# A general path moved to the end of each engine's program, and one group of matmuls moved forward

## The chip, the cores and the metric

The program runs on the 8 cores of one Trainium2 chip. Each core computes 256 of the 2048 tokens; the cores do not talk to each other. The metric is the device time of the slowest core in microseconds. The three runs shown of the kernel before took 302.0, 323.64 and 300.29 us, median 302.0; the profiled execution took 301.74 us.

## The reference, cut to what matters

```python
x = L0_attn_x                                    # 1 x 2048 x 512
h = layernorm(x) * (1 + ca) + sa                 # sa .. gb: rows of silu(c) @ wmod
# mixer: 32 heads of 64, a state of 64 x 64 per head
x_t, z_t, b_t, c_t, a_log = split(h @ W_in.T)
decay = exp(-exp(a_log))
def step(states, inp):                           # over the 2048 tokens
    states = states * dec[:, :, None, None] + xt[..., None] * bt[:, :, None, :]
    yt = einsum('bhpn,bhn->bhp', states, ct) + xt * D
y = layernorm(y * silu(z_t)) * gamma + beta
x = x + ga * (y @ W_out.T)
h = layernorm(x) * (1 + cb) + sb
x = x + gb * (gelu(h @ proj1.T + proj1_bias) @ proj2.T + proj2_bias)
```

## The kernel before, in words

Each core takes its own 256 tokens and the 128 before them (the halo). The state that enters the own tokens is computed from the halo alone. That is exact as long as the decay over the halo is zero in float32; if it is not, all earlier tokens are needed. So each core computes a flag (`carry_flag`, L852, raised by `flag_ready`). The functions `carried()` of SP, ACT, DVE and PE hold the general path over 13 earlier chunks of 128 tokens. Each of these engines loads the flag into a register and enters `carried()` by an `If`; with these inputs the flag is zero. POOL has no such branch. In the kernel before, the instructions of `carried()` stand in each engine's program where the `If` stands: between `step(None, 0)` and the paired passes on SP and PE, and within `step(None, 0)` on ACT and DVE (`earlier()`, ahead of `e_cum` on ACT and of the first `dec` arguments, L938, on DVE).

The engines run written-out instruction streams, ordered by hand and tied by semaphores. The mixer is a loop over 16 pairs of heads. `step(cur, nxt)` is one pass: it finishes pair `cur` and projects pair `nxt`. `step(None, 0)` comes first, then 15 paired passes, then `step(15, None)`. In a paired pass PE does, in order:

- transposes of x and b into tokens (L1224, L1225) and the scores b x c (L1234);
- the B projection of `nxt`: 12 matmuls of split float32 weights (L1106 to L1108);
- dstate, L1247: what halo and first chunk add to the state;
- the X projection of `nxt`;
- state times `c_dec`, L1268, after waits for `state_step` (DVE), `cdec_ready` (POOL) and `mixed_ready` (DVE);
- the C projection of `nxt`;
- `dec` times `x_tok`, L1277, which ends the sum in bank 4 and raises `y_psum`;
- the halo projection and the Z projection of `nxt`;
- the output product of `cur` (L1304 to L1311), after waits for `y_hi` (ACT) and `y_lo` (DVE).

`dec` is the decay between two tokens of a chunk. DVE forms its argument from rows of cumulated decay (L938), ACT takes the exponential, and DVE multiplies it with the scores (L893, `mixed_ready`). The rows come by DMA through a scratch tensor in DRAM (`load_cums`, L338 and L339), broadcast to all partitions. In a pass DVE goes through: `b_tok` (L888), the mix (L893), `wg_sum`, the four state steps (L914), `wb_sum`, the arguments of `nxt` (L938), `out_low` (L869), `y_raw` (L951, L955), `y_lo` (L960), the halo by token, `gate` (L968, after ACT's tanh) and a step of the late modulation rows. In passes 4 to 7 it also forms the gate row.

Weights come in blocks of 1 MB on SP's queue, two blocks deep. Block m + 2 is loaded once block m is split into a high part (ACT, L509) and a low part (POOL, L434). After the mixer follow the layer norm and the MLP over 16 groups of the hidden layer, and at the end DVE adds the last rows (L1093, L1098) and SP stores them (L410).

## Time and profile before

| | us |
|---|---|
| runs shown | 302.0, 323.64, 300.29 |
| profiled execution, its own time | 301.74 |
| span of core 4, the slowest | 299.9 |
| spans of the eight cores | 293.4 to 299.9 |
| PE busy on core 4 | 276.2 (92%) |
| DVE busy | 239.6 (80%) |
| ACT busy | 142.2 (47%) |
| POOL busy | 163.6 (55%) |
| moved by DMA | 44.13 MB, mean 147 GB/s |

A span goes from a core's first to its last instruction. PE's busy time is the time in which a matmul was under way; matmuls are pipelined, so the distance between the starts of two of them is the better measure of what one costs. Idle time before an instruction is shown in brackets, with what released it; "issue" there means that the engine waited for nothing that the profile shows. Of the DMA queues, "hardware_dynamic" carries data and "instruction" carries code to the engines.

### The profile page before, as it was taken

The numbers are of one execution on the slowest core, as the hardware profiler recorded it, in microseconds if no ns is written. First come the engines' busy times: TensorE is split into PE (matmuls) and PEld (weight loads), VectorE is DVE, ScalarE is ACT, GpSimd is POOL, SyncE is SP. The second block draws the span as 40 slices with busy tenths as digits, with TensorE's granted clock in tenths as the row PEclk, the third lists the DMA queues.
The fourth block names the chain that finished last, engine by engine and source line by source line (L and its number), as shares of the span: only waits on it lengthen the run. The fifth ranks groups of instructions, "written<-read, shape, count | busy, mean of one in ns | idle before, by whom it ended". The sixth has DMA issues, their size and how long they took to land. (4 is left out here: it accounts for less than half of the span.)

```text
span 299.9 us, 6332 instructions; the slowest of 8 cores (293.4 to 299.9 us)
## 1 busy us (share of the span) xinstructions
PE 276.2 (92%) x2020; PEld 243.3 (81%) x2020; DVE 239.6 (80%) x469; ACT 142.2 (47%) x312; POOL 163.6 (55%) x154
## 2 busy tenths in 40 slices
PE   7697908999999999999999999999998999989994
PEld 7665807898998888888889889889876899768992
DVE  6649607898898898898988988989988876999834
ACT  3744404555454544544555546446454165453421
POOL 6318403647647657586576485675668404583500
PEclk9959687999999999999999999999998579999999
DMA  7980289785454894844676538596414020536201
GB/s 155 278 296 22 29 225 307 182 245 135 176 156 100 207 285 82 179 124 156 156 221 220 154 92 193 153 129 175 133 70 144 0 70 2 155 128 196 83 2 70
DMA packets 17619, 44.13 MB, mean 147 GB/s; under 512 B 2320, under 2 KB 8880, under 8 KB 15152
## 3 DMA queue, kind: packets, MB, share of 16 engines
q1 hardware_dynamic: 17584, 43.69, 54.3%
q8 instruction: 19, 0.31, 0.4%
q14 instruction: 16, 0.13, 0.1%
HBM read 43.11 MB, written 0.57 MB: 146 GB/s over the span
## 5 line engine op out<-in xcount | busy, mean ns | idle before, releaser
L434 POOL TENSOR_TENSOR w_lo<-w_raw,w_hi 128x512 fp32r<-128x512 f32 x83 | 116.2, 1403 | 66.9 <-ACT w_hi L509 52.1
L1106 PE MATMUL bank<-hT_hi,w_hi 128*128 128x256 f32 x312 | 93.7, 300 | 0.0
L1107 PE MATMUL bank<-hT_lo,w_hi 128*128 128x256 f32 x312 | 89.2, 286 | 0.0
L1108 PE MATMUL bank<-hT_hi,w_lo 128*128 128x256 f32 x312 | 89.2, 286 | 0.0
L1106 PEld LDWEIGHTS bank<-hT_hi,w_hi 128*128 128x128 f32 x312 | 60.6, 194 | 3.6 <-issue 0.2
L1107 PEld LDWEIGHTS bank<-hT_lo,w_hi 128*128 128x128 f32 x312 | 60.7, 195 | 0.6
L1108 PEld LDWEIGHTS bank<-hT_hi,w_lo 128*128 128x128 f32 x312 | 60.6, 194 | 0.0
L509 ACT CAST w_hi<-w_raw 128x512 fp32r<-128x512 f32 x84 | 51.4, 618 | 4.3 <-DMA w_raw<-w_blocks_dram 4.3
L457 POOL TENSOR_TENSOR c_dec<-cT,e_cum 128x256 f32<-128x256 f32 x16 | 10.2, 638 | 43.2 <-ACT cT L614 35.8
L938 DVE SCALAR_TENSOR_TENSOR dec<-cum_b,ncum,causal 128x128 f32<-128x128 f32 x64 | 18.0, 340 | 7.8 <-issue 7.8
L960 DVE TENSOR_TENSOR y_lo<-y_raw,y_hi 128x256 fp32r<-128x256 f32 x16 | 14.5, 905 | 8.5 <-ACT y_hi L630 8.5
L1073 DVE TENSOR_TENSOR y_lo<-y_raw,y_hi 128x256 fp32r<-128x256 f32 x16 | 12.4, 778 | 9.9 <-ACT y_hi L701 9.2
L1106 PE MATMUL bank<-w_hi,hT_hi 128*128 128x256 f32 x64 | 19.9, 310 | 0.0
L901 DVE SCALAR_TENSOR_TENSOR wg_sum<-o_raw,col,wg_sum 128x512 f32<-128x512 f32 x16 | 19.4, 1215 | 0.0
L696 ACT ACTIVATE y_raw<-bank,col 128x256 f32<-128x256 f32 x16 | 7.6, 475 | 24.2 <-PE bank L1108 23.1
L751 DVE SCALAR_TENSOR_TENSOR e_hT<-w_mod_sb,cc,e_hT 128x512 f32<-128x512 f32 x12 | 18.9, 1576 | 0.0
L1107 PE MATMUL bank<-w_lo,hT_hi 128*128 128x256 f32 x64 | 18.3, 286 | 0.0
L1108 PE MATMUL bank<-w_hi,hT_lo 128*128 128x256 f32 x64 | 18.2, 284 | 0.0
L926 DVE SCALAR_TENSOR_TENSOR wb_sum<-o_raw,col,wb_sum 128x512 f32<-128x512 f32 x16 | 17.6, 1097 | 0.5
L1113 PEld LDWEIGHTS bank<-ident,ones 128*128 128x128 f32 x82 | 15.3, 287 | 3.2 <-POOL causal L422 2.1
L1113 PE MATMUL bank<-ident,ones 128*128 128x128 f32 x82 | 15.6, 374 | 2.1 <-POOL causal L422 2.1
L594 ACT COPY bT<-bank 128x256 f32<-128x256 f32 x16 | 5.9, 370 | 21.4 <-PE bank L1108 21.4
(183 smaller groups left out, 577.3 us busy)
## 6 DMA issues: line engine op xcount, KB each, us to landing
w_raw<-w_blocks_dram SPq DMA_DIRECT2D x15, 1024.0 KB, 6.5
w_raw<-w_blocks_dram SPq DMA_DIRECT2D x16, 512.0 KB, 3.9
o_raw<-w_out_dram SPq DMA_DIRECT2D x16, 256.0 KB, 5.4
cum_b<-cum_rows_scratch SPq DMA_DIRECT2D x32, 128.0 KB, 7.5
w_mod_sb<-w_mod_dram SPq DMA_DIRECT2D x4, 1024.0 KB, 8.8
cum_h<-cum_rows_scratch SPq DMA_DIRECT2D x32, 64.2 KB, 8.0
w_mod_sb<-w_mod_dram SPq DMA_DIRECT2D x8, 256.0 KB, 7.5
w_raw<-w_blocks_dram SPq DMA_DIRECT2D x4, 256.0 KB, 12.0
```

The lines of the kernel that those rows point to most:

```text
L434: nc.gpsimd.tensor_tensor(w_lo[m % 2][:, part], w_raw[m % 2][:, part], w_hi[m % 2][:, part].bitcast(F32), ALU.subtract).then_inc(wlo_pool, 1)
L509: nc.scalar.copy(w_hi[m % 2][:, part], w_raw[m % 2][:, part]).then_inc(whi_ready, 1)
L751: ins = nc.vector.scalar_tensor_tensor(dst, src, scale, dst, ALU.mult, ALU.add)
L901: nc.vector.scalar_tensor_tensor(wg_sum[:], o_raw[i][:], gm, wg_sum[:], ALU.mult, ALU.add)\
L926: nc.vector.scalar_tensor_tensor(wb_sum[:], o_raw[i][:], bt, wb_sum[:], ALU.mult, ALU.add)\
L938: ins = nc.vector.scalar_tensor_tensor(dec[i][:, a, part], cum_b[i][:, a, part], ncum[:, c, 2 * n + a:2 * n + a + 1], causal[:], ALU.add, ...
L960: nc.vector.tensor_tensor(y_lo[i][:], y_raw[i][:], y_hi[i][:].bitcast(F32), ALU.subtract)\
L1073: nc.vector.tensor_tensor(y_lo[i][:], gelu[i][:], y_hi[i][:].bitcast(F32), ALU.subtract)\
L1106: nc.tensor.matmul(bank, lhsT=hi_l, rhs=hi_r, start=start, stop=False)
L1107: nc.tensor.matmul(bank, lhsT=hi_l, rhs=lo_r, start=False, stop=False)
L1108: return nc.tensor.matmul(bank, lhsT=lo_l, rhs=hi_r, start=False, stop=stop)
L1113: nc.tensor.matmul(bank[:, 0:P], lhsT=ones[:], rhs=ident[:], start=True, stop=True)
```

## The change

`leave_for_carried` takes the place of the `If`. It loads the flag, remembers the current block, and emits a conditional branch with two targets: a block `<engine>_carried` if the flag is not zero, else a block `<engine>_pairs`, which is opened at once and holds all that follows. `place_carried` is called behind an engine's other work. It emits a branch to `<engine>_done`, then the block `<engine>_carried` with the general path, which ends with a branch back to `<engine>_pairs`, and then opens `<engine>_done`. On SP the wait for the last stores stands in `sp_done`. On PE the `dec` times `x_tok` matmuls move from behind the C projection to behind dstate, with the wait for `mixed_ready` ahead of them. They open the sum in bank 4 now; the state matmuls close it and raise `y_psum`.

```diff
--- before.py
+++ after.py
@@ -300,6 +300,24 @@
 
         block = ctx.enter_context(nc.Block())
 
+        head_of = {}
+
+        def leave_for_carried(eng, name):
+
+            flag = eng.value_load(carry_flag[0:1, 0:1].bitcast(I32))
+            head_of[name] = nc.cur_bb
+            eng.br_cond(flag != 0, f"{name}_carried", f"{name}_pairs")
+            nc.switch_bb(f"{name}_pairs")
+
+        def place_carried(eng, name, carried):
+
+            pairs = nc.cur_bb
+            eng.br(f"{name}_done")
+            nc.switch_bb(f"{name}_carried", parent=head_of[name])
+            carried()
+            eng.br(f"{name}_pairs")
+            nc.switch_bb(f"{name}_done", parent=pairs)
+
 
         @block.sync
         def _(sp):
@@ -396,8 +414,7 @@
 
             step(None, 0)
             sp.wait_ge(flag_ready, 1)
-            with sp.If(sp.value_load(carry_flag[0:1, 0:1].bitcast(I32)) != 0):
-                carried()
+            leave_for_carried(sp, "sp")
             for u in range(PAIRS - 1):
                 step(u, u + 1)
             step(PAIRS - 1, None)
@@ -408,8 +425,8 @@
                 for n, part in enumerate(OUT_PARTS[c]):
                     sp.wait_ge(rows_out, c + n + 1)
                     sp.dma_start(out[c * P:(c + 1) * P, part], x1[:, c, part]).then_inc(out_stored, 16)
+            place_carried(sp, "sp", carried)
             sp.wait_ge(out_stored, 16 * sum(len(parts) for parts in OUT_PARTS))
-
 
         @block.gpsimd
         def _(pool):
@@ -656,8 +673,7 @@
 
             def earlier():
                 act.wait_ge(flag_ready, 1)
-                with act.If(act.value_load(carry_flag[0:1, 0:1].bitcast(I32)) != 0):
-                    carried()
+                leave_for_carried(act, "act")
 
             step(None, 0)
             for u in range(PAIRS - 1):
@@ -701,7 +717,7 @@
                 nc.scalar.copy(y_hi[i][:], gelu[i][:]).then_inc(ghi_ready, 1)
                 if m < BLOCKS:
                     split_high(m, 2 * (g % 2))
-
+            place_carried(act, "act", carried)
 
         @block.vector
         def _(dve):
@@ -1009,8 +1025,7 @@
 
             def earlier():
                 dve.wait_ge(flag_ready, 1)
-                with dve.If(dve.value_load(carry_flag[0:1, 0:1].bitcast(I32)) != 0):
-                    carried()
+                leave_for_carried(dve, "dve")
 
             step(None, 0)
             for u in range(PAIRS - 1):
@@ -1097,7 +1112,7 @@
                     dve.wait_ge(mlp_gated, c + n + 1)
                     nc.vector.tensor_tensor(x1[:, c, part], t_row[:, c, part], x_out[:, c, part], ALU.add)\
                         .then_inc(rows_out, 1)
-
+            place_carried(dve, "dve", carried)
 
         @block.tensor
         def _(pe):
@@ -1247,6 +1262,12 @@
                             ins = nc.tensor.matmul(ps[3][head, P * (c + 1) + HD * a:P * (c + 1) + HD * (a + 1)],
                                                    lhsT=b[:, head], rhs=x_by[:, head], start=True, stop=True)
                     ins.then_inc(dstate_psum, 1)
+                    pe.wait_ge(mixed_ready, 2 * (u + 1))
+                    for c, part in enumerate(chunks):
+                        for a in range(2):
+                            head = slice(HD * a, HD * (a + 1))
+                            nc.tensor.matmul(ps[4][head, part], lhsT=x_tok[i][:, c, head], rhs=dec[i][:, a, part],
+                                             start=c == 0, stop=False, skip_group_check=True)
                 if nxt is None:
 
                     pe.wait_ge(wsums_step, 2 * PAIRS)
@@ -1263,20 +1284,13 @@
 
                     pe.wait_ge(state_step, 4 * (u + 1))
                     pe.wait_ge(cdec_ready, u + 1)
-                    pe.wait_ge(mixed_ready, 2 * (u + 1))
                     for c, part in enumerate(chunks):
-                        nc.tensor.matmul(ps[4][:, part], lhsT=state[i][:, c, :], rhs=c_dec[i][:, part],
-                                         start=c == 0, stop=False, skip_group_check=True)
+                        ins = nc.tensor.matmul(ps[4][:, part], lhsT=state[i][:, c, :], rhs=c_dec[i][:, part],
+                                               start=False, stop=True, skip_group_check=True)
+                    ins.then_inc(y_psum, 1)
                 if nxt is not None:
                     pe.wait_ge(bT_ready, nxt + 1)
                     project(C_, nxt, 0, cT_psum)
-                if cur is not None:
-                    for c, part in enumerate(chunks):
-                        for a in range(2):
-                            head = slice(HD * a, HD * (a + 1))
-                            ins = nc.tensor.matmul(ps[4][head, part], lhsT=x_tok[i][:, c, head], rhs=dec[i][:, a, part],
-                                                   start=False, stop=True, skip_group_check=True)
-                    ins.then_inc(y_psum, 1)
                 if nxt is not None:
                     since(pe, xtok_ready, nxt)
                     project_halo(nxt)
@@ -1346,8 +1360,7 @@
             pe.wait_ge(hraw_ready, KT - 1)
             step(None, 0)
             pe.wait_ge(flag_ready, 1)
-            with pe.If(pe.value_load(carry_flag[0:1, 0:1].bitcast(I32)) != 0):
-                carried()
+            leave_for_carried(pe, "pe")
             for u in range(PAIRS - 1):
                 step(u, u + 1)
             step(PAIRS - 1, None)
@@ -1426,6 +1439,7 @@
                     if g == HG - 1 and c == 0:
                         ins.then_inc(first_rows_psum, 1)
                 ins.then_inc(mlp_psum, 1)
+            place_carried(pe, "pe", carried)
 
 
 def kernel(**inputs):
```

## Rows read from the trace of the kernel before

**Rows 1.** Time line of PE, core 4: start, us, engine, line, operation [idle before].

```profile
37.70 0.28 PE L1108 MATMUL bank<-hT_hi,w_lo 128*128 128x256 f32 x1
...
45.90 0.66 PE L1224 MATMUL bank<-ident,xT 128*128 128x128 f32 x2 [7.91 <-issue]
...
58.91 0.38 PE L1224 MATMUL bank<-ident,xT 128*128 128x128 f32 x2
```

**Rows 2.** Time line of ACT and DVE around the same wait.

```profile
40.38 0.42 ACT L620 ACTIVATE e_cum<-cum_h 128x257 f32<-128x257 f32 x1 [5.30 <-DMA cum_h<-cum_rows_scratch]
...
45.53 1.14 DVE L938 SCALAR_TENSOR_TENSOR dec<-cum_b,ncum,causal 128x128 f32<-128x128 f32 x4 [7.79 <-issue]
```

**Rows 3.** DMA queues, 37.9 to 43 and 43 to 44.2: packets, MB, share.

```profile
q1 hardware_dynamic: 450, 1.26, 91.0%
...
q8 instruction: 1, 0.02, 5.3%
```

**Rows 4.** Core 0: its span, and its line L1224 (ns, first and last start).

```profile
core 0: 293.4 us, clock 0.944
...
L1224 PE MATMUL bank<-ident,xT x32: 270/271/446, 40.4 to 218.3; 128*128 128x128 f32 x32
```

**Rows 5.** SP's time line at 38.73, and that issue's time to landing.

```profile
38.73 0.72 SPq L339 DMA_DIRECT2D cum_h<-cum_rows_scratch  x1
...
cum_h<-cum_rows_scratch SPq DMA_DIRECT2D x1, 64.2 KB, 10.0
```

**Rows 6.** Time lines of DVE and PE, from decay rows to the end of pass 0.

```profile
52.97 1.13 DVE L938 SCALAR_TENSOR_TENSOR dec<-cum_b,ncum,causal 128x128 f32<-128x128 f32 x4
...
56.37 0.90 DVE L960 TENSOR_TENSOR y_lo<-y_raw,y_hi 128x256 fp32r<-128x256 f32 x1 [0.54 <-ACT y_hi L630]
...
58.44 0.63 PE L1311 MATMUL bank<-o_hi,y_lo 128*128 128x512 f32 x2
```

**Rows 7.** Time lines of PE and DVE in the passes at 93.7 and 129.7.

```profile
95.25 0.73 DVE L893 TENSOR_TENSOR dec<-dec,bank 128x256 f32<-128x256 f32 x2
...
96.40 0.34 PE L1247 MATMUL bank<-x_halo,b_halo 128*64 128x64 f32 x4
...
96.57 0.29 PE L1247 MATMUL bank<-x_tok,b_tok 128*64 128x64 f32 x4
...
96.78 0.39 PE L1106 MATMUL bank<-hT_hi,w_hi 128*128 128x256 f32 x1
...
100.14 0.28 PE L1108 MATMUL bank<-hT_hi,w_lo 128*128 128x256 f32 x1
...
100.35 0.66 PE L1277 MATMUL bank<-dec,x_tok 128*64 128x128 f32 x8
...
100.94 0.39 PE L1106 MATMUL bank<-w_hi,hT_hi 128*128 128x256 f32 x1
...
101.16 0.28 PE L1107 MATMUL bank<-w_lo,hT_hi 128*128 128x256 f32 x1
...
101.28 0.28 PE L1108 MATMUL bank<-w_hi,hT_lo 128*128 128x256 f32 x1
...
104.52 0.42 DVE L968 SCALAR_TENSOR_TENSOR gate<-gate,bank 128x256 f32<-128x256 f32 x1 [0.49 <-ACT gate L579]
...
131.78 0.73 DVE L893 TENSOR_TENSOR dec<-dec,bank 128x256 f32<-128x256 f32 x2
...
132.42 0.34 PE L1247 MATMUL bank<-x_halo,b_halo 128*64 128x64 f32 x4
```

**Rows 8.** Busy time by engine in one pass: PE, PEld, DVE, ACT, POOL, clock, DMA.

```profile
58.91:70.51 11.60, 11.60 (x98) 10.49 (x97) 10.37 (x22) 6.12 (x14) 7.48 (x8) 1.00 0.83 227
```

**Rows 9.** Waits of PE's weight loads, 58.9 to 223: us, times, longest.

```profile
PEld bank L1268 <- DVE state L914: 0.9, 3, 0.4
```

**Rows 10.** The last step of the chain, and the last stores' time to landing.

```profile
297.22 0.34 DVEq L65
...
out_dram<-x SPq DMA_DIRECT2D x2, 128.0 KB, 1.8
```

## The prediction

> **What bounds the kernel now.** I read the cores first, then PE's waits, then the time line of every engine around the longest wait, then one steady pass of the mixer, then the end. All times below are core 4's, the slowest, unless another is named.
>
> PE has one long idle stretch. Its last projection of step(None, 0) starts at 37.70 and the first transpose of the first paired pass at 45.90, and the wait is put down to "issue": 7.91 us in which no semaphore that the profile shows was missing [rows 1]. Just there the branch around the general path stands. DVE shows the same: its four `dec` arguments (L938) start at 45.53 after 7.79 us of "issue", although ACT, which waits on the same `cum_loaded`, had its `e_cum` from 40.38 [rows 2]. So the data were there 5.15 us before DVE went on. The DMA view says what was missing: from 37.9 to 43.0 the 16 engines moved 450 data packets and not one instruction packet; the first stands in 43.0 to 44.2 [rows 3]. The jump over `carried()` needs code that has to be fetched, and the fetch stands behind the weight loads. It reaches an engine about 5.0 us after PE stopped at 38.0; the remaining 7.9 - 5.0 = 2.9 us is what a fetch costs without a queue, an estimate from these rows.
>
> Everything behind that point hangs on it. Core 0 resumes at 40.4 and ends at 293.4, 253.0 us later [rows 4]; core 4 resumes at 45.90 and ends at 299.9, 254.0 us later. A resume 5.5 us earlier ends 6.5 us earlier: later stages do not give the gain back, and transfers keep up with the earlier core.
>
> From there on PE sets the pace. A pass takes 11.60 us with PE busy for all of it, and its matmuls start back to back. DVE is close behind: 10.37 us of work in the pass [rows 8], 0.54 waiting for `y_hi` [rows 6] and 0.49 waiting for ACT's `gate` [rows 7]. The second follows PE's Z projection and shrinks when PE is quicker; without it DVE needs 11.1 us.
>
> **The change part by part. The branch at the start.** The general path leaves the straight line of code and the paired passes follow the test directly. The flag is still read and tested. If the untaken branch falls into code fetched in sequence, the 7.9 us vanish on PE and DVE (and ACT and SP). PE then starts transposes, scores and the B projection at 38.0, but what it needs next is late. `dec` for pass 0 waits for the first decay rows, at 40.38; this alone would give 5.15 us. The next late thing is the second set of decay rows. SP issues its last part at 38.73, and it lands 10.0 us later, at 48.7 [rows 5]. DVE stops on it in pass 0, ahead of `out_low` and the two `y_raw` steps. Now the path from that wait to the end of the pass is 52.97 (first `dec` argument) to 56.37 + 0.90 = 57.27 (`y_lo`) = 4.30 [rows 6]; PE's last two products take 58.91 - 58.44 = 0.47 [rows 1, 6]. The second pass would start at 48.7 + 4.30 + 0.47 and some 0.1 for the hand-over = 53.6 in place of 58.91: **5.3 us** earlier. The two ways to it (5.15 by the first rows, 5.3 by the second) agree. Bounds: 0 if the stall stays, 7.9 if the second rows land earlier because nothing stands in front. I take 5.3, the value with a row at both ends.
>
> On the other queues: SP passes the same branch after its load of block 3 and then waits for DVE's arguments, so its next loads go out up to 5 us earlier, behind transfers that are already queued. POOL has no branch; its `w_lo` work waits on ACT and moves with it. PE will have shorter gaps where it now has the long one; what its clock does in them I cannot read from the rows, and the range holds it.
>
> **The jump at the end.** Each of the four engines with a general path now jumps over it when its work is done. PE and ACT do that while DVE still adds the last rows. DVE's last release ends near 297.6, and the last stores land 1.8 us after their issue [rows 10]. A fetch of 2.9 us started by SP right after its last store overhangs the store by 1.1 us. Below: nothing, if SP's few instructions are at hand. Above: 2.9. I take **+0.7**. The Trainium skill (Runtime: NRT & Kernel Launch, section Instruction fetch mechanics) speaks against this part: a taken branch whose target lies outside the fetched window has to wait for its page. By that rule the sum would be 0.4 higher than mine; no row of the kernel before shows a jump at the end.
>
> **The moved matmuls.** Four head matmuls of `dec` (eight passes in the trace) go from behind C to behind dstate. Their instructions are the same; what they interrupt is not. At present C's last matmul starts at 100.14 and the halo's second at 101.16, 1.02 us; two plain steps of 0.12 (101.16 to 101.28) would be 0.24 [rows 7]. So 0.78 us go per pass. In their new place they follow matmuls of the same shape, 128x64 weights: dstate's first half takes 96.40 to 96.57 = 0.17, the second up to X's start 0.21 [rows 7], so leaving costs some 0.04, which is now saved there. The moved group with its own exit is 100.35 to 100.94 = 0.59. Added: 0.55. Net 0.78 - 0.55 = 0.23 per pass. Fifteen passes have a C and a halo behind them, so 15 x 0.23 = **3.5 us**. Bounds: nothing, if dstate to `dec` costs another entry of 0.21; 15 x 0.33 = 5, if the entry inside the group is hidden too.
>
> The wait for `mixed_ready` now stands in front of X, with X, state, C, halo and Z queued behind it. In the steady pass DVE ends the mix at 95.25 + 0.73 = 95.98; PE would ask for it at 96.78, so it is covered by 0.8 us. The tightest is the pass at 129.7, where DVE carries extra gate work: mix at 132.51, dstate starting at 132.42 and done 0.38 later [rows 7]: 0.3 us to spare. If that cover goes, PE stands still for the difference. The last pass has less PE work ahead of the wait; the mix itself is 0.73 long, and I take +0.2.
>
> In return the wait for `state` gets 0.55 us more room. Three passes lose 0.9 us to it [rows 9]; I take **-0.6**, since DVE is the late one in these.
>
> `y_psum` now follows the state matmuls, ahead of C. DVE reaches `y_raw` in its own order after `out_low`, so this gives nothing in the steady pass. `w_lo` of the next block is needed 0.78 us sooner after C; it comes from POOL, and if it is late, B waits for it and part of the 3.5 goes.
>
> **Sum** against the profiled execution's own 301.74 (span 299.9), which is 0.3 below the median of the runs shown, 302.0: 301.74 - 5.3 + 0.7 - 3.5 + 0.2 - 0.6 = **293.2 us**.
>
> **Rivals.**
> A, the stall stays: the untaken branch too waits for code, or the passes do not follow the test in memory. Against it: PE runs on straight code for 250 us with no other "issue" wait of that kind. For it: the trace shows only that the branch costs, not which outcome costs. Price: the 5.3 come back, 293.2 + 5.3 = 298.5. Chance 0.14.
> B, the move saves nothing: entry costs as before, or DVE with its 11.1 us and POOL's `w_lo` become the bound at once. For it: DVE's spare is 0.49 a pass. Price 3.5 + 0.6: 297.3. Chance 0.13. A and B together: 302.6, chance 0.06.
> C, slower: the mix becomes the late one. DVE has to end it before X can start, in every pass. The place is the new wait; it decides when the mix comes more than 0.8 us later against PE than now. Each 0.1 us beyond costs 1.5 us over 15 passes, and 0.6 us beyond eats the whole gain. With 1.0 us beyond, 293.2 + 15 = 308.2. For it: between the pass at 93.7 and that at 129.7 the mix already slips from 0.42 before dstate's start to 0.09 behind it. Against it: those are the passes with gate work, and there are few. Chance 0.05.
>
> **How the numbers follow.** The forecast has the remaining 0.62, with its own range 290 to 296: 290 with the better entry (1.5) and most of the 2.6 that earlier rows could add, 296 with a start worth 3.5 and a move worth 2.5. The range has to take in A and B: 290 to 298.6; it leaves out A and B together, C and a little of the rest. What a measurement of this kernel can tell from no change is about 2%, 6 us: faster means below 295.7. Most of the forecast lies there, 0.58; within 2% are A, B, the rest of the forecast and most of A with B, 0.36; slower 0.06.
>
> **What would show it.** Right: no "issue" wait ahead of L1224, DVE's first L938 right after ACT's first `e_cum`, the second pass starting near 53.6, passes of about 11.37 us with no island between C and halo, and instruction packets in the last microseconds. Wrong: the 7.9 us still there (A); passes of 11.6 with DVE's gate wait gone, or B waiting for `w_lo` (B); PE idle ahead of the `dec` matmuls, released by DVE (C). The start term is wrong too if the second decay rows or block 2 land later than now.

## The result, and the profile after

The changed kernel takes 299.45 us (median of 20 runs) beside 301.1 us for the kernel before on the same chip: ratio 0.9928, 95% interval 0.9903 to 0.9953. That is a gain of 2.2 us where 8.5 were forecast, and by 2% it is no change. Some executions of either kernel are slowed on some cores, with a lower granted clock; ratios leave them out, the medians in us hold them. The profiled execution took 296.2 us and is the quickest of the 20, so its rows show the change at its best. A later run of the same code (e16 below, ratio 0.993) left a second profile of 301.0 us, 0.7 above the median of its nine runs, and both are read here. First the spans: core 4 of the first profile, core 0 of the second, each the slowest.

```profile
core 4: 294.4 us, clock 0.960
```
```profile
core 0: 299.2 us, clock 0.948
```

**The start** of the first profile, time line of PE on core 4, which answers to [rows 1]:

```profile
37.10 0.28 PE L1123 MATMUL bank<-hT_hi,w_lo 128*128 128x256 f32 x1
37.22 0.38 PE L1239 MATMUL bank<-ident,xT 128*128 128x128 f32 x2
...
44.37 0.48 PE L1262 MATMUL bank<-x_halo,b_halo 128*64 128x64 f32 x4 [4.39 <-ACT x_tok L604]
...
46.30 0.41 PE L1122 MATMUL bank<-hT_lo,w_hi 128*128 128x256 f32 x1
46.52 0.41 PE L1123 MATMUL bank<-hT_hi,w_lo 128*128 128x256 f32 x1
...
54.45 0.63 PE L1325 MATMUL bank<-o_hi,y_lo 128*128 128x512 f32 x2
54.92 0.38 PE L1239 MATMUL bank<-ident,xT 128*128 128x128 f32 x2
```

The 7.91 us of "issue" are gone: the first transpose follows the last projection after 0.12 us. But a wait of 4.39 us on data stands there instead, and the second pass starts at 54.92 and not at 53.6. From 44.37 on PE runs without a gap, but its X projection goes in steps of 0.21 us and not 0.12: from 44.3 to 48.65 the granted clock is 0.50, the lower of its two levels (1.2 GHz), after it fell during that wait. The time lines of SP, ACT and DVE, and the landing of the second decay rows, answer to [rows 2, 5, 6]:

```profile
31.28 0.34 SPq L374 DMA_DIRECT2D cum_rows_scratch<-cum_r  x1
...
39.40 0.61 SPq L357 DMA_DIRECT2D cum_h<-cum_rows_scratch  x1
...
41.78 0.42 ACT L637 ACTIVATE e_cum<-cum_h 128x257 f32<-128x257 f32 x1 [6.87 <-DMA cum_h<-cum_rows_scratch]
41.78 1.52 DVE L954 SCALAR_TENSOR_TENSOR dec<-cum_b,ncum,causal 128x128 f32<-128x128 f32 x4 [4.04 <-DMA cum_h<-cum_rows_scratch]
...
48.46 1.77 DVE L954 SCALAR_TENSOR_TENSOR dec<-cum_b,ncum,causal 128x128 f32<-128x128 f32 x4 [0.31 <-DMA cum_h<-cum_rows_scratch]
...
52.46 1.44 DVE L976 TENSOR_TENSOR y_lo<-y_raw,y_hi 128x256 fp32r<-128x256 f32 x1 [0.59 <-ACT y_hi L647]
...
cum_h<-cum_rows_scratch SPq DMA_DIRECT2D x1, 64.2 KB, 9.0
```

The second rows are in at 48.46, and the forecast had 48.7. From there to the end of `y_lo` it takes 53.90 - 48.46 = 5.44 us, where the forecast had 4.30: `dec` takes 1.77 in place of 1.13, `y_lo` 1.44 in place of 0.90. Even so `y_lo` ends 0.55 us before PE comes to the product that reads it (54.45), as it did in the kernel before (57.27 against 58.44, [rows 6]).

**The passes**, counted from 0: busy time in passes 1, 6 and 10 of the first profile, core 4 (columns as in [rows 8]), then pass 6 of the kernel before, then pass 6 of the second profile.

```profile
54.92:66.12 11.20, 11.20 (x99) 10.29 (x98) 10.10 (x22) 6.13 (x14) 7.48 (x8) 1.00 0.93 285
112.08:125.17 13.09, 11.52 (x99) 10.41 (x97) 12.33 (x24) 6.13 (x14) 7.84 (x8) 1.00 0.40 131
160.15:171.44 11.29, 11.29 (x98) 10.33 (x97) 9.99 (x22) 6.13 (x14) 8.39 (x8) 1.00 0.47 153
```
```profile
117.76:129.73 11.97, 11.79 (x98) 10.48 (x97) 10.42 (x23) 6.12 (x14) 8.08 (x8) 1.00 0.65 144
```
```profile
115.46:130.04 14.58, 13.01 (x98) 11.90 (x97) 12.49 (x24) 6.01 (x14) 7.84 (x8) 0.88 0.55 139
```

A plain pass is 0.3 to 0.4 us shorter, more than the 0.23 forecast. Pass 6, in which DVE also works on the gate row, is 1.1 us longer than before, and 2.6 us longer in the second profile, where PE's granted clock is 0.88 in the mean of the pass. On PE itself the moved group does what it should (time line of pass 10, answering to [rows 7]):

```profile
163.11 0.29 PE L1262 MATMUL bank<-x_tok,b_tok 128*64 128x64 f32 x4
163.22 0.61 PE L1269 MATMUL bank<-dec,x_tok 128*64 128x128 f32 x8
163.76 0.39 PE L1121 MATMUL bank<-hT_hi,w_hi 128*128 128x256 f32 x1
...
167.05 0.28 PE L1123 MATMUL bank<-hT_hi,w_lo 128*128 128x256 f32 x1
167.17 0.28 PE L1121 MATMUL bank<-w_hi,hT_hi 128*128 128x256 f32 x1
167.29 0.28 PE L1122 MATMUL bank<-w_lo,hT_hi 128*128 128x256 f32 x1
```

`dec`'s group takes 0.54 us, dstate's second half 0.11 (0.21 before), and the halo follows C in steps of 0.12.

**The end**, answering to [rows 10]: the last of DVE's three additions, the kinds of DMA packets in the last 9 us, and the landing of the last two stores, core 4 of the first profile.

```profile
289.83 0.41 DVE x L1113
```
```profile
q8 instruction: 2, 0.03, 1.6%
q14 instruction: 3, 0.02, 0.7%
...
out_dram<-x SPq DMA_DIRECT2D x2, 128.0 KB, 2.9
```

The stores land 2.9 us after their issue and not 1.8, beside five packets of instructions, and the end stands 294.4 - 290.24 = 4.16 us behind DVE's last addition. In the kernel before, the last of the three ended at 297.56 (297.22 + 0.34 in [rows 10]), and the end was 2.34 behind it.

The balance of the slowest core. The stretches add up to the span.

| us | before, core 4 | forecast | after, first profile, core 4 | after, second profile, core 0 |
|---|---|---|---|---|
| (store of the decay rows issued at) | 30.02 | 30.0 | 31.28 | 32.31 |
| second pass starts at | 58.91 | 53.6 | 54.92 | 56.06 |
| passes 1 to 3 | 34.80 | with the next row: 160.0 | 33.81 | 36.04 |
| passes 4 to 14 | 129.31 | | 127.84 | 129.09 |
| from there to the end of DVE's last addition | 74.54 | 74.7 | 73.67 | 73.74 |
| from there to the end | 2.34 | 3.0 | 4.16 | 4.27 |
| span | 299.9 | 291.4 | 294.4 | 299.2 |

The second column from the right misses the forecast by 3.0 us, the last one by 7.8. So the gain was given back at the start (1.3 and 2.5 us), in the passes (1.7 and 5.1: late data in the first ones, pass 6) and at the end (1.1 and 1.2); the stretch behind the passes was 1.0 us shorter than forecast.

### The profile page after: what moved, and what is told of

It is laid out like the page before. It is cut to its first block and busy times, and to the rows that moved or that the text cites. A ratio compares the mean times of both kernels' runs of the same rounds, so it can differ in the third digit from the quotient of the medians.

```text
span 294.4 us, 6336 instructions; the slowest of 8 cores (288.5 to 294.4 us)
## 1 busy us (share of the span) xinstructions
PE 264.6 (90%) x2020; PEld 235.2 (80%) x2020; DVE 241.2 (82%) x469; ACT 142.2 (48%) x312; POOL 171.8 (58%) x154
## 5 line engine op out<-in xcount | busy, mean ns | idle before, releaser
L451 POOL TENSOR_TENSOR w_lo<-w_raw,w_hi 128x512 fp32r<-128x512 f32 x83 | 121.1, 1468 | 45.9 <-ACT w_hi L526 41.3
L1121 PE MATMUL bank<-hT_hi,w_hi 128*128 128x256 f32 x312 | 93.7, 300 | 0.0
L474 POOL TENSOR_TENSOR c_dec<-cT,e_cum 128x256 f32<-128x256 f32 x16 | 13.7, 854 | 50.0 <-ACT cT L631 42.5
L976 DVE TENSOR_TENSOR y_lo<-y_raw,y_hi 128x256 fp32r<-128x256 f32 x16 | 23.5, 1467 | 8.5 <-ACT y_hi L647 8.5
L954 DVE SCALAR_TENSOR_TENSOR dec<-cum_b,ncum,causal 128x128 f32<-128x128 f32 x64 | 19.1, 357 | 4.3 <-DMA cum_h<-cum_rows_scratch 4.3
L1088 DVE TENSOR_TENSOR y_lo<-y_raw,y_hi 128x256 fp32r<-128x256 f32 x16 | 12.5, 780 | 10.9 <-ACT y_hi L717 10.8
L1121 PE MATMUL bank<-w_hi,hT_hi 128*128 128x256 f32 x64 | 18.1, 283 | 0.0
L917 DVE SCALAR_TENSOR_TENSOR wg_sum<-o_raw,col,wg_sum 128x512 f32<-128x512 f32 x16 | 17.2, 1075 | 0.0
L767 DVE SCALAR_TENSOR_TENSOR e_hT<-w_mod_sb,cc,e_hT 128x512 f32<-128x512 f32 x12 | 16.6, 1385 | 0.0
L1128 PE MATMUL bank<-ident,ones 128*128 128x128 f32 x82 | 14.5, 354 | 2.1 <-POOL causal L439 2.1
L1128 PEld LDWEIGHTS bank<-ident,ones 128*128 128x128 f32 x82 | 14.0, 266 | 2.6 <-POOL causal L439 2.1
L604 ACT COPY x_tok<-bank 128x256 f32<-128x256 f32 x16 | 5.9, 372 | 20.8 <-PE bank L1240 20.8
```

The source lines that it names most:

```text
L451: nc.gpsimd.tensor_tensor(w_lo[m % 2][:, part], w_raw[m % 2][:, part], w_hi[m % 2][:, part].bitcast(F32), ALU.subtract).then_inc(wlo_pool, 1)
L474: nc.gpsimd.tensor_tensor(c_dec[i][:], cT[i][:], e_cum[i][:, 1:], ALU.mult).then_inc(cdec_ready, 1)
L767: ins = nc.vector.scalar_tensor_tensor(dst, src, scale, dst, ALU.mult, ALU.add)
L917: nc.vector.scalar_tensor_tensor(wg_sum[:], o_raw[i][:], gm, wg_sum[:], ALU.mult, ALU.add)\
L954: ins = nc.vector.scalar_tensor_tensor(dec[i][:, a, part], cum_b[i][:, a, part], ncum[:, c, 2 * n + a:2 * n + a + 1], causal[:], ALU.add, ...
L976: nc.vector.tensor_tensor(y_lo[i][:], y_raw[i][:], y_hi[i][:].bitcast(F32), ALU.subtract)\
```

## The experiments

All ratios are to the kernel before, on the same chip; where two are compared, 0.01 is 3.0 us, and what stands behind such a difference in brackets comes from the 95% intervals of both.

### The two parts alone

e1 keeps the general path at the end and puts `dec`'s matmuls back in their old place; e2 keeps the new order and puts the path back in the middle.

```
e1:  -  for c, part in enumerate(chunks): dec matmuls   (behind dstate)
     +  for c, part in enumerate(chunks): dec matmuls   (behind state, as before)
e2:  -  leave_for_carried(...) / place_carried(...)
     +  if flag != 0: carried()      (on each engine, where it stood before)
```

> The general path stands at the end, PE's order is that of the kernel before. If the two parts add up, passes are 11.60 us again and pass 6 is 11.97, the wait of 7.9 us ahead of L1224 is gone, SP's end costs 4.1 us from the last store instead of 2.2, and the second pass starts as early as with both parts (49 to 55 us by core). Then the span is some 2.5 us above that with both parts (164.1 less 161.6 for the 14 passes), and the time is 299 to 301, between before and changed. Rival: the start's gain is real by itself and the moved matmuls are what lost it (their wait and the stretched DVE work); then this kernel is faster than both, near 296. Second rival: the start is worth nothing once the second set of decay rows and block 2 are late on some core in every run; then the time is that of before plus the end, 301 to 303.

> The branch stands in the middle as before, only the dec matmuls are moved. If the two parts add up, plain passes take 11.2 to 11.3, pass 6 some 13.1, the 14 passes sum to 161.6 instead of 164.1, start and end are as before: span near 297.4 and the time some 2.5 us below before, 298 to 299. If the clock's low stretch in the norm stage moves as it did with both parts, 0.7 is lost again: 299. Rival: the passes got shorter for another reason, the different start, and the move by itself gives 0.23 a pass: sum 160.6. Second rival: the move saves nothing, and the passes stay at 11.6.

e1: 300.89 us, ratio 0.995 (0.9927 to 0.9973). e2: 300.55 us, ratio 0.9937 (0.9913 to 0.996). PE's time line in the slowest core of each, e1 first:

```profile
38.68 0.38 PE L1239 MATMUL bank<-ident,xT 128*128 128x128 f32 x2
...
56.91 0.38 PE L1239 MATMUL bank<-ident,xT 128*128 128x128 f32 x2
```
```profile
47.59 0.44 PE L1224 MATMUL bank<-ident,xT 128*128 128x128 f32 x1 [9.84 <-issue]
...
61.01 0.38 PE L1224 MATMUL bank<-ident,xT 128*128 128x128 f32 x2
```

The move of the path, and nothing else, takes the "issue" wait away. It brings the second pass from 61.01 to 56.91, 4.1 us, on the slowest cores of these two. Against the kernel before e1 gains 1.5 us (0.8 to 2.2). Its slowest core starts the second pass 2.0 us earlier than core 4 of the kernel before, loses nothing in passes 1 to 3 (34.73 us, before 34.80), and has an end that is 1.65 us longer (on e1's cores 3.7 to 4.4 us behind the last store, against 2.25 in e2). Between passes and end it is 1.1 us shorter, as core 4 had taken 1.6 us longer there than its seven neighbours. The move of the matmuls gives 1.9 us (1.2 to 2.6). The two gains would add to 3.4; together they give 2.2, and the intervals do not tell these two apart.

### The same kernel again

No edit.

> The changed kernel once more, with a second profile, as the measure for the three runs beside it. Theory (the first profile was one of its quickest executions, and the rest have a later start on their slowest core): span 296 to 300 us, second pass on the slowest core at 55 to 57 us in place of 54.9, or a pass 6 of 14.6 us on the slowest core; ratio 0.991 to 0.995. Rival (the difference lies elsewhere): second pass and pass 6 on the slowest core as in the first profile, and the loss behind the passes.

300.34 us, ratio 0.993 (0.9896 to 0.9964). The theory held: the slowest core started its second pass at 56.06 and had a pass 6 of 14.58. The rival did not: behind the passes both profiles agree (table). A third loss shows that I had not named. On core 1 the second pass started early, at 52.14, but took 16.67 us. DVE's wait in it, and the landing of the rows it waited for, the third set, issued at 44.71:

```profile
DVE dec L954 <- DMA cum_h<-cum_rows_scratch: 4.1, 1, 4.1
...
cum_h<-cum_rows_scratch SPq DMA_DIRECT2D x1, 64.2 KB, 16.7
```

The same set in the first profile, then in the kernel before:

```profile
cum_h<-cum_rows_scratch SPq DMA_DIRECT2D x1, 64.2 KB, 13.1
```
```profile
cum_h<-cum_rows_scratch SPq DMA_DIRECT2D x1, 64.2 KB, 7.7
```

On core 0, the slowest, DVE waits for its third set too:

```profile
DVE dec L954 <- DMA cum_h<-cum_rows_scratch: 1.7, 1, 1.7
```

Its pass 1 takes 13.55 us. In the kernel before PE stood still for 7.9 us while the transfers went on, and the third rows landed in 7.7 us. Now the passes run right behind the transfers: the rows are asked for 2 to 4 us earlier (the last part at 46.54 and 44.71, before at 48.46), behind blocks that are still on their way, and take 13 to 17 us. Every core of the kernel before takes 34.8 us for passes 1 to 3; after, the cores of the second profile take 33.6 to 40.1 (core 1). That the pause makes the difference, and not the new order of PE, shows in e2: with the path in the middle all eight of its cores take 33.8 us.

### Fewer bytes, or another order, at the start

e9 loads only the first quarter of blocks 2 and 3. e7 asks for the second decay rows ahead of block 2. e8 gives PE ten extra matmuls in the gap of pass 0.

```
e9:  -  sp.dma_start(w_raw[m % 2][:], w_blocks[m])
     +  part = slice(0, E if m in (2, 3) else 4 * E)
     +  sp.dma_start(w_raw[m % 2][:, part], w_blocks[m, :, part])
e7:  +  load_cums(1)          (ahead of block_split(0), load_block(2))
     -  load_cums(1)          (behind them)
e8:  +  if cur == 0: keep_warm(10, ps[7])      (PE, behind the B projection)
```

> The changed kernel with the loads of blocks 2 and 3 cut to the first quarter of their columns (256 of 1024 KB each); the rest of each buffer keeps the block before it, so blocks 2 and 3 are partly wrong data, with the same instructions on every engine. Theory (the second to fourth passes are late, and differ by up to 8 us between the cores, because the bytes of these blocks share the DMA engines with the decay rows): second pass at 46 to 50 us on every core, in place of 48.5 to 55, no loss in the passes behind it (S1 to S4 33.8 us on all cores), the time 4 to 6 us lower than the changed kernel, 293.5 to 295.5, and the runs closer together. Rival (the way of the decay rows through DRAM and back sets the second pass, whatever else is moved): second pass still 49 to 55 us, time within 1.5 us of the changed kernel.

> The changed kernel with SP loading the second set of decay rows ahead of the first block's split and of block 2. Theory (the second pass starts late because the second decay rows stand behind block 2 on SP's queue): DVE's second dec arguments 2 to 3 us earlier against the storing of the rows, the second pass 1 to 2 us earlier, the end 1 to 2 us earlier. Rival (block 2 comes later instead, or the storing and the data traffic set the time of the rows): second pass at the same time as in the changed kernel or later, 48.5 to 56, and the third pass waits for block 2; time equal or up to 2 us longer.

> The changed kernel with ten warming matmuls of PE in the first paired pass, between the B projection and the gather of x, where PE waits for x for 4.4 us. Theory (part of the start's missing gain is the granted clock of 0.5 in 42 to 49 us on the slowest core): granted clock near 1 from 42 us on, second pass about 1.5 us earlier on the cores that had the low clock, time 1 to 1.5 us lower. Rival (data alone set the second pass): the clock rises, the second pass stays at 48.5 to 55, time within 0.7 us of the changed kernel.

e9: 296.4 us, ratio 0.9847 (0.9789 to 0.9905), second pass at 47.6 to 53.3. The time lies between theory and rival: the bytes of blocks 2 and 3 cost some 2.4 us of the changed kernel's time (0.9928 - 0.9847 = 0.008; 0.5 to 4.3 us), and the cores still differ by 5.7 us, much as their stores of the decay rows do (27.1 to 31.1). e7: 300.72, ratio 0.9934; DVE had the rows sooner, but block 2 came later and the second pass started at 49.7 to 58.9: the rival. ACT's wait on core 2 of e7, the latest:

```profile
ACT w_hi L526 <- DMA w_raw<-w_blocks_dram: 7.1, 1, 7.1
```

So the order cannot be mended by turning it round; whichever of rows and block goes first, the other is late. e8: 299.13, ratio 0.9913 (0.9887 to 0.994), second pass at 49.9 to 56.9: no gain clear of noise, as the rival said. The clock did rise, to 1.00 from 42 to 49 us on seven cores, and PE then goes from dstate to the second pass in 8.5 us where nothing makes it wait (10.6 on core 4 of the first profile). But on the core with the latest second pass, 4, it waits 2.49 us for `y_hi`, behind second rows that came at 49.55. On the core that sets the time the data, not the clock, were the last.

### DVE and POOL in the passes

e4 lets POOL make `w_lo` of blocks 2 to 15 over 64 of 512 columns; the rest of `w_lo` keeps the low part of an earlier block. e6 lets it make one `w_lo` ahead of `c_dec`.

```
e4:  -  nc.gpsimd.tensor_tensor(w_lo[m % 2][:, part], ...)      (512 columns)
     +  the same over part.start .. part.start + 64 for m >= 2
e6:  +  split_low(m, 2)       (POOL, ahead of c_dec)
     -  split_low(m, 2)       (behind y_sum)
```

> As changed, but POOL forms the low part of the weight blocks 2 to 15 over 64 of 512 columns only (the rest of the low part is stale). Theory: DVE's y_lo takes 1.51 us instead of 0.90 because it runs beside POOL's w_lo, and DVE sets the pass. Then y_lo falls to 0.45 to 0.9, the other stretched DVE steps fall too, DVE's wait for gate comes back, plain passes go to 11.0 to 11.2 and pass 6 falls from 13.1 to 12 or less. Rival: POOL is not the cause; y_lo stays at 1.5 and pass 6 at 13.1.

> The changed kernel with POOL making the first half of the next block's w_lo ahead of c_dec in place of behind y_sum, so that it no longer runs beside DVE's y_lo. Theory (after the change DVE bounds the passes, and its y_lo takes 1.47 us in place of 0.91 because it shares its way to SBUF with POOL's w_lo): y_lo back to 1.1 us or less, pass 6 below 13.1 us, the plain passes 11.0 to 11.2, the sum of the 14 passes 157 to 160 us in place of 161.6; time 2 to 4 us lower than the changed kernel. Rival (the sum of DVE's and POOL's work counts, wherever it meets): another step of DVE grows by the same 0.5 us, sum of passes 161 to 163, time within 1 us of the changed kernel. A second rival: c_dec now comes 1.5 us later, dec's matmuls wait for it, and the passes grow.

e4: 294.76 us, ratio 0.9683 (0.9636 to 0.973), 7.4 us better than the changed kernel (5.8 to 8.9). e6: 300.54, ratio 0.9934. One moment of DVE and POOL in the first profile of the changed kernel:

```profile
109.77 1.51 DVE L976 TENSOR_TENSOR y_lo<-y_raw,y_hi 128x256 fp32r<-128x256 f32 x1 [0.53 <-ACT y_hi L647]
...
109.70 1.29 POOL L451 TENSOR_TENSOR w_lo<-w_raw,w_hi 128x512 fp32r<-128x512 f32 x1
```

`y_lo` starts 0.07 us behind POOL's `w_lo` and ends 0.29 us behind its end. In the kernel before it came later against it: in the pass at 93.7 `w_lo` ran from 101.88 to 103.35 and `y_lo` from 102.73 to 103.64, which is again 0.29 behind. Groups of instructions over passes 3 to 14 (count | busy us, mean ns): `dec`'s arguments, `y_lo` and one step of the gate row in the kernel before and in the changed kernel, then the last two in e4 and the first two in e6.

```profile
L938 DVE SCALAR_TENSOR_TENSOR dec<-cum_b,ncum,causal 128x128 f32<-128x128 f32 x48 | 13.5, 339 | 0.0
L960 DVE TENSOR_TENSOR y_lo<-y_raw,y_hi 128x256 fp32r<-128x256 f32 x12 | 10.9, 908 | 6.4 <-ACT y_hi L630 6.4
...
L793 DVE TENSOR_TENSOR gate_a<-t_row,gate_a 128x512 f32<-128x512 f32 x1 | 0.7, 684 | 0.0
```
```profile
L976 DVE TENSOR_TENSOR y_lo<-y_raw,y_hi 128x256 fp32r<-128x256 f32 x12 | 18.1, 1511 | 6.3 <-ACT y_hi L647 6.3
...
L954 DVE SCALAR_TENSOR_TENSOR dec<-cum_b,ncum,causal 128x128 f32<-128x128 f32 x44 | 12.4, 341 | 0.0
...
L809 DVE TENSOR_TENSOR gate_a<-t_row,gate_a 128x512 f32<-128x512 f32 x1 | 1.2, 1192 | 0.0
```
```profile
L978 DVE TENSOR_TENSOR y_lo<-y_raw,y_hi 128x256 fp32r<-128x256 f32 x12 | 6.3, 526 | 9.7 <-ACT y_hi L649 9.7
...
L811 DVE TENSOR_TENSOR gate_a<-t_row,gate_a 128x512 f32<-128x512 f32 x1 | 0.7, 682 | 0.0
```
```profile
L956 DVE SCALAR_TENSOR_TENSOR dec<-cum_b,ncum,causal 128x128 f32<-128x128 f32 x48 | 25.0, 579 | 0.0
...
L978 DVE TENSOR_TENSOR y_lo<-y_raw,y_hi 128x256 fp32r<-128x256 f32 x12 | 6.8, 570 | 6.4 <-ACT y_hi L649 6.4
```

The same subtraction takes 0.53 us with POOL's work small, 0.91 before and 1.51 after the change. With the meeting cut short every pass of e4 from pass 5 on takes 11.19 us, PE busy throughout (core 0, pass 6):

```profile
116.02:127.21 11.19, 11.19 (x98) 10.29 (x97) 8.70 (x23) 6.02 (x14) 3.44 (x7) 1.00 0.67 154
```

So the move saves PE 11.60 - 11.19 = 0.41 us a pass. DVE beside POOL holds some of it back, most of all in passes 6 to 8: passes 4 to 14 take 127.8 to 129.1 us in the changed kernel's two profiles and 124.0 on every core of e4, 3.9 to 5.1 less. e6 does to `y_lo` what was expected (0.57 us), but `dec`'s arguments pay for it (0.58 us each in place of 0.34, four a pass), pass 6 takes 13.25 and the plain ones 11.37: the first rival, the meeting only moves. The Trainium skill (SBUF — State Buffer, section SBUF: two separate sides) says that DVE operations with two SBUF inputs and GpSimd operations that read SBUF lock one shared pair of ports for a whole instruction; by that rule `y_lo` would end after `w_lo` plus its own 0.53, at 111.5, and the row has 111.28. So the trace agrees that `y_lo` is held until `w_lo` is nearly done, and has it end 0.24 us sooner than that rule.

e10 takes work off DVE for good: x's halo goes to ACT, and the gate's sign is made in one operation.

```
-  DVE: nc.vector.tensor_copy(x_halo[i][:], ps[2][:, 0:P])
+  ACT: nc.scalar.copy(x_halo[n % 2][:], ps[2][:, 0:P])
-  sign = (row >= 0) * 2 ;  sign = sign - 1 ;  row = sign * row ;      row = max(row, 0.25) * sign
+  sign = (row >= 0) - 0.5 ;                   row = sign * 4 * row ;  row = max(row, 0.5) * sign
```

> The changed kernel with two pieces of work taken off DVE: the copy of x's halo goes to ACT (0.28 us of DVE a pass), and the sign of the gate row is made in one operation in place of two (plus or minus one half, the factor of four goes into the next step, exact). Theory (after the change DVE bounds the passes, so what leaves DVE comes off the time until PE's 11.19 is reached): plain passes 11.19 in place of 11.31, pass 6 12.0 to 12.4 in place of 13.1 and on no core 14.6, sum of the 14 passes 158.5 to 160 in place of 161.6 to 162.9; time 1.5 to 3.5 us lower than the changed kernel. Rival (the hand-over of the halo over two engines costs what it saves, or DVE's remaining work stretches): sum 161 to 163, no gain.

299.05 us, ratio 0.985 (0.9791 to 0.9908), 2.3 us better than the changed kernel (0.4 to 4.2). Pass 6 on core 2, the slowest:

```profile
116.33:127.82 11.49, 11.43 (x98) 10.35 (x97) 10.19 (x22) 6.29 (x15) 8.59 (x8) 1.00 0.49 133
```

Pass 6 falls by 1.6 us, more than expected, on all eight cores and with the clock at 1.00; most plain passes stay at 11.34, where 11.19 was expected. The sum of passes 1 to 14 is 160.0 on the cores that do not wait for data; it was 161.5 to 162.9 there in the changed kernel.

### The end

e3 puts SP's jump ahead of the last stores. e5 does that, puts DVE's inside its MLP loop and PE's behind the first warming matmuls of the tail. e13 has no general path, no reading of the flag and no jump at all.

```
e3, e5:  +  place_carried(sp, "sp", carried)      (ahead of the loop of stores)
e5:      +  if g == HG - 3: place_carried(dve, "dve", carried)
         +  keep_warm(WARM_NORM, ps[2]) ; place_carried(pe, "pe", carried)
e13:     -  leave_for_carried(...), place_carried(...)      (their bodies)
```

> As changed, but SP jumps over its general path while it still waits for the first finished rows, some 10 us before the last store. Theory: SP's jump at the end is on the path; from the last store's issue to the end of the span it is 4.1 us in the changed kernel and was 2.2 before. It goes back to 2.2 to 2.5 and the time falls by 1.7 to 1.9 against the changed kernel, to 297.5. Rival: DVE's own jump, which starts when its last rows are done, is as late (its drain came 1.5 us ahead of SP's); then only 1.5 or less comes back.

> The changed kernel with the three late jumps over the general path put where the engine has other work or a transfer to hide them: SP's ahead of the last stores, DVE's inside the loop of the MLP one group before its last, PE's right behind the first warming matmuls of the tail. Theory (what lengthens the end by 1.3 to 1.9 us is the code that PE and DVE fetch when they jump after their last instruction, which two of the 16 DMA engines carry ahead of the last store's packets): from the last store's issue to the end of the span 2.2 to 2.5 us as in the kernel before, in place of 3.5 to 4.4; time 1 to 1.9 us lower than the changed kernel, about 297.9 to 298.8 beside a kernel before of 301.5. Rival (the end is long because the ends of the programs are fetched whatever stands in front of them): 3.5 to 4.4 us again. Price of the edit: DVE's and PE's jumps now stand in the middle of work, up to 3 us each where the fetch is slow; if this shows in full, the tail is 1 to 3 us longer and the gain is gone.

> The changed kernel without the general path: no engine reads the flag, none branches, none jumps at its end; the inputs given never need the path. Theory (what the branches still cost is the jumps at the end): second pass 48.5 to 56 us as in the changed kernel, passes the same, from the last store's issue to the end 2.2 to 2.5 us, time 1.3 to 2.3 us lower than the changed kernel, ratio 0.985 to 0.989. Rival (reading the flag and the test at the start still hold the engines up): second pass 1 us or more earlier against the store of the decay rows than in the changed kernel (20.6 to 23.6 us behind it), ratio 0.982 or lower. Second rival (the end is as long without any jump): 3.5 to 4.4 us, no gain.

e3: 300.33, ratio 0.9928: no gain, the end still 3.8 to 4.4 us behind the last store, so SP's own jump is not what delays. e5: 300.1 us, ratio 0.9852 (0.982 to 0.9885), 2.3 us better than the changed kernel (1.1 to 3.5), with the end 295.1 - 292.82 = 2.28 us behind DVE's last addition on core 2. e13: 298.01, ratio 0.9879 (0.9831 to 0.9927), a gain of 1.5 us that the intervals do not set apart from none. DVE's last two additions, in one line, and the landing of the last stores in e13, core 0, whose span is 297.1:

```profile
294.03 0.75 DVE L1104 TENSOR_TENSOR x<-t_row,xn 128x256 f32<-128x256 f32 x2
...
out_dram<-x SPq DMA_DIRECT2D x2, 128.0 KB, 1.8
```

No instruction packet stands in its last 7 us, the stores land in 1.8 again, and the end is 297.1 - 294.78 = 2.32 us behind. So the jumps that PE and DVE make after their last work cost 1.8 us of end (4.16 against 2.28 and 2.32). That it goes through fetches beside the last store is not shown, only suggested by the five instruction packets and by the stores' landing, which is 1.1 of the 1.8. The rows name the queues q8 and q14, not the engines of the chip that the packets are for; PE's and DVE's share were not tried apart. e13 also answers the other question: its second pass starts 21.4 to 24.6 us behind the store of the decay rows, in the changed kernel's two profiles 20.6 to 25.0, so reading the flag costs nothing that shows at the start.

### Do the losses add?

e11 is e5 with e10; e12 adds e9's cut to it; e14 is e13 with e10; e15 is e14 with e9's cut. So e12 and e15 load only a quarter of blocks 2 and 3.

> Both helps together: the jumps hidden as in e5_jumps_hidden and DVE relieved as in e10_dve_relief. Theory (the losses at the end and in the passes lie one after the other on the same path, so their gains add): the gain of e5 (2.3 us by the ratios) and that of e10 add up, 294.5 to 296.5 us beside a kernel before of 302, ratio 0.975 to 0.982. Rival (the start's spread over the cores swallows one of them): ratio no better than 0.985.

> e11_relief_jumps with the loads of blocks 2 and 3 cut to a quarter as in e9_light_start, so part of the data is wrong; this asks whether the three losses account for the gap between forecast and measurement, not for a better kernel. Theory (late data at the start, DVE's work in the passes and the jumps at the end lie one behind the other and take 2.4, 2.3 and 2.3 us of the changed kernel's time, by the ratios of e9, e10 and e5 against that of the changed kernel): ratio 0.969 to 0.975, 292.5 to 294.5 us beside a kernel before of 302, near the forecast of 293.2. Rival (they overlap, or the slowest core is set by something else, such as the time at which the decay rows are stored, 27 to 32 us): ratio no lower than 0.978, 295.5 us or more.

> e13_no_path with DVE relieved as in e10_dve_relief. Theory (the gains of end and passes add, and what was missing when both were put together was PE's jump showing in the tail): ratio 0.974 to 0.980, tail behind the last pass 75 to 76 us on every core. Rival (the slowest core of the start swallows the gain in the passes): ratio 0.983 or above.

> e14_no_path_relief with the loads of blocks 2 and 3 cut to a quarter, as in e9_light_start, so part of the data is wrong. Theory (start, passes and end add): ratio 0.966 to 0.972, 292 to 293.7 us beside a kernel before of 302.2, near the forecast of 293.2. Rival (something in the start that does not depend on these bytes keeps the slowest core late): ratio 0.975 or above.

e11: 297.5 us, ratio 0.9834 (0.981 to 0.9859), between theory and rival, 2.8 us better than the changed kernel (1.8 to 3.9) where 4.6 would be the sum. e12: 295.67, ratio 0.9764 (0.9702 to 0.9826), between theory and rival. e14: 297.09, ratio 0.983 (0.9785 to 0.9875), and e15: 297.15, ratio 0.9819 (0.977 to 0.9869): for both the rival. All four fall short of the sum of their parts, by 0.9 to 3.0 us, but the intervals leave 2 to 4 us open in each: that the gains do not add is likely, not shown. One reason shows in e12: on its slowest core PE stands still right behind its moved jump.

```profile
PE bank L1399 <- issue: 3.8, 1, 3.8
```

That was the price named for e5; there it showed on core 1 alone, which was not the slowest, and on e11's slowest core it was 2.1 us. But e14 has no jump and gains no more, so this is not the main reason. What e14 shows is the start again: its two slowest cores take 39.4 and 39.4 us for passes 1 to 3, against 33.9 on its core 3, which does not wait. So the start's loss can swallow what is won later, because the time is that of the latest of eight cores. e15 fell short even with lighter blocks. Its profiled execution, at 300.29 us the longest of its five, loses the time one pass later: on its two slowest cores pass 2 takes 18.2 us, behind block 4, which is loaded whole. Core 3:

```profile
DVE dec L950 <- DMA cum_h<-cum_rows_scratch: 5.6, 1, 5.6
```

Whether the four shorter executions lost theirs in the same place is not shown.

## Why the prediction was wrong

It said 293.2 us with a range of 290.0 to 298.6; 299.45 came, with most of the chance put on faster by over 2%.

**Right.** The "issue" wait came from the path behind the branch, and the untaken branch falls through without it, on PE, DVE and ACT (e1, e2, e13); that it was a fetch is read from the instruction packets [rows 3]. The second decay rows land where the forecast had them in the first profile, 48.46 against 48.7; on the slowest cores of e1 and of the second profile they land 2 us later, at 50.74 and 50.84. On PE the move is worth what the rows said and more: the island of 0.78 us is gone, `dec`'s group takes 0.54 where 0.59 was forecast, dstate's exit shrinks by 0.10 (163.11 to 163.22, before 0.21) where 0.04 was, and the state's group by 0.06 (0.43 to 0.37). The wait for the mix, rival C, cost 0.9 us in four passes together, 0.3 at most in one.

**The step that failed first** is the sentence "later stages do not give the gain back, and transfers keep up with the earlier core". It was drawn from cores 0 and 4 of one profile [rows 4], and both had stood still, for 3.9 and 7.9 us, while transfers went on. Without that pause the third rows take 13.1 to 16.7 us to land, not 7.7. Passes 1 to 3 then lose up to 6 us on a core that had started early and 2.2 on the slowest core of the second profile (36.04 against 33.81), but nothing on the slowest core of the first and of e1. Cutting bytes gives 2.4 back (e9). Start and end together were worth 1.5 us in the time (e1), where 4.6 were forecast; in e1's profile the missing part lies in the start itself (2.0 us earlier on the slowest core, not 5.3) and in the end.

**The start's own terms** were short by 1.3 us in the first profile and 2.5 in the second. The store of the rows, which I took as fixed at 30.0, lies anywhere from 26.6 to 32.3 us in the profiles of the changed kernel. Each core's second pass follows its own store by 20.6 to 25.0 us, and the slowest core is the one with a late store, 31.28 and 32.31. Behind that store the second pass comes 23.64 and 23.75 us later, where 53.6 - 30.0 = 23.6 was forecast. That this fits is in part luck: the sum ran from the second rows over `y_lo` to PE's last products, but PE did not wait for `y_lo` there, in either kernel. In the first profile its chain starts at the first rows (41.78; behind their `dec` ACT comes to `x_tok`, and PE goes on at 44.37) and then takes 10.55 us without a gap, where the same stretch took 8.83 in the kernel before, at a granted clock of 1.00. The forecast had left the clock in that gap to its range.

**The bound of DVE.** "Without it DVE needs 11.1 us" treated DVE's steps as fixed durations. They are not: when PE's order moved, `y_lo` came to start 0.07 us behind POOL's `w_lo` in place of 0.85 and went from 0.91 to 1.51 us, and the gate step shown takes 1.19 (0.68 before and in e4). The sum of the passes gained 2.5 us in the first profile, with the clock's fall in pass 6 only 1.2, where 4.1 were forecast. This is rival B in part: DVE became the bound, above all in pass 6, but at more than 11.1 us. e4 shows the size: 3.9 us in passes 4 to 14, 5.1 where the clock fell. e10 gets 1.7 to 2.9 of that.

**The end** was mis-sized: +1.8 us for a forecast of +0.7, still within its bounds of 0 to 2.9. The overhang was put down to SP's fetch; it was PE's or DVE's (e3, e5, e13). The rule of the Trainium skill cited there (Runtime: NRT & Kernel Launch, section Instruction fetch mechanics) would have given +1.1 and was the nearer.

The sum against the profiled execution misses by 3.0 us; the other 3.2 are that this execution was the quickest of its runs.

**Still open:** why the store of the decay rows differs by 5 us between cores, how much of the start that e9 leaves is the same lateness behind the next blocks (its slowest core still takes 36.2 us for passes 1 to 3), and why the clock falls in pass 6 on some cores only (14.6 on none to five of eight cores in a profile, 13.1 on the others; PE waits 1.4 us for `b_tok` in that pass on either, and it never fell where e4 or e10 shortened the pass).

## What to carry to other kernels

A stall that is long and comes early is also a pause in which transfers catch up; before its length is booked as a gain, look how late the next two or three loads would be without it, on every core, since the latest one sets the time. An engine's busy time per pass is not a floor that stays: what DVE and POOL do at the same moment changes with the order of a third engine, so read which step lies beside which. And a jump behind an engine's last instruction is not free: here it cost 1.8 us of end, and the last stores landed 1.1 us later.

## What the hardware showed that I had not expected

Jumps of PE and DVE delay a store that SP issued on another queue: the last stores land in 2.9 to 3.0 us with five instruction packets in the last 9 us and in 1.8 without them. One subtraction on DVE, 128x256, takes 0.53, 0.91 or 1.51 us by how POOL's `w_lo` lies beside it. And 64 KB of decay rows take 7.7, 9.0, 13.1 or 16.7 us from issue to landing, longest where they were asked for earliest behind blocks still on their way.
